# Mask fill of four of eight score banks moved to ScalarE, with a new order of work on VectorE, GpSimd and ScalarE

### Which function is being tuned?

```python
def xattn(x, cond):                      # 8 heads of 8 channels, window 16
    q = Wq @ x + bq; k = Wk @ cond + bk; v = Wv @ cond + bv
    k, v = pad(k, 8, 7), pad(v, 8, 7)    # along the positions
    k_win, v_win = k[:, :, idx], v[:, :, idx]      # idx = t + 0..15
    attn = softmax(einsum('bhdt,bhdtw->bhtw', qh, k_win) * hd ** -0.5)
    return Wo @ einsum('bhtw,bhdtw->bhdt', attn, v_win) + bo

x = x + xattn(layernorm(x), ctx)
W = (nibbles(qweight) - nibbles(qzeros)[g_idx]) * scales[g_idx]   # 512 x 512
x = x + (layernorm(x) @ W).astype(float16) + bias
```

### Which lines change?

Four of the eight banks of a step (0, 2, 5 and 6) get their successor's mask from ACT, which copies minus `window` into the bank in PSUM once the exponentials are out; PE then only adds its 24 products to it, and waits for the new semaphore `windowed` in place of `exped`. On the three other engines pieces move between slots or within them: on DVE the block-diagonal copies of v (`v_diagonals`), both turns of v, the last two rests of the probabilities and the moments of the next x; on ACT the layer norm of the next x, one slot earlier, and `take_out` ahead of the exponentials in slot 7; on POOL one of the two output additions and the half sums. In the first step q is laid out by quarters, so that the first scores wait for one quarter, and the dequantisation's shift and mask are one instruction.

```diff
@@ -51,6 +51,7 @@
 SUM_LAG, NORM_LAG = 2, 3
 TURN_LAG, REST_LAG, VALUE_LAG, TAKE_LAG = 4, 5, 6, 7
 S_BANKS = 2
+FILLED = (0, 2, 5, 6)
 ENDING = 5
 WARM = 2
 LAST_ON_BANK = {0: 6, 1: 7}
@@ -124,10 +125,10 @@
         xn = sb("xn", [P, PAIRS, T])
         q32 = sb("q32", [P, T])
         k32 = sb("k32", [P, T])
-        q_parts = sb("q_parts", [P, 2, PAIRS, 2, T // 2], F16)
+        q_parts = sb("q_parts", [P, 4, PAIRS, 2, T // 4], F16)
         k_parts = sb("k_parts", [P, 2, PAIRS, T], F16)
         k_diag = [sb(f"k_diag{i}", [P, PAIRS, 2, 2, TP], F16) for i in range(2)]
-        q_diag = sb("q_diag", [P, 2, PAIRS * 2 * NU // 2, H, QB], F16)
+        q_diag = sb("q_diag", [P, 4, PAIRS * 2 * NU // 4, H, QB], F16)
         v_pairs = sb("v_pairs", [P, 2, TP, 2], F16)
         v_parts = [sb(f"v_parts{i}", [P, 2, 2 * NU * KB], F16) for i in range(2)]
         v_diag = sb("v_diag", [P, 2, NU, H, NB, HD], F16)
...
@@ -387,10 +390,15 @@
                     sp.wait_ge(q_zeroed[half], 1)
                 else:
                     sp.wait_ge(scored, at.shift(-1).after(8, 4 * half + 3))
+                quarters_of_q(range(2 * half, 2 * half + 2), q_spread[half])
+
+            def quarters_of_q(some, signal):
+
+                rows = slice(some[0], some[-1] + 1)
                 for h in range(H):
-                    sp.dma_start(q_diag[h:P:H, half, :, h, :],
-                                 q_parts[h:P:H, half, :, :, :].rearrange("p q a (u t) -> p (q a u) t", t=QB)
-                                 ).then_inc(q_spread[half], 16)
+                    sp.dma_start(q_diag[h:P:H, rows, :, h, :].rearrange("p f u t -> p (f u) t"),
+                                 q_parts[h:P:H, rows, :, :, :].rearrange("p f q a (u t) -> p (f q a u) t", t=QB)
+                                 ).then_inc(signal, 16)
 
             def step(at, done2, done, cur, nxt):
                 more = at.k + 2 < STEPS
@@ -432,8 +440,11 @@
                 sp.dma_start(words[c], rows).then_inc(words_in, 16)
             sp.dma_start(bv_sb, bv.rearrange("(j e) -> j e", e=2).unsqueeze(0).broadcast_to([NB, 32, 2])
                          ).then_inc(bv_in, 16)
-            spread_q(Step(0, 0), 0)
+            sp.wait_ge(q_rest, 2)
+            sp.wait_ge(q_zeroed[0], 1)
+            quarters_of_q(range(0, 1), q_first)
             load_x(Step(0, 1))
+            quarters_of_q(range(1, 2), q_spread[0])
             spread_q(Step(0, 0), 1)
             load_c(Step(0, 1))
             sp.dma_start(bo_sb, twice(bo.unsqueeze(1))).then_inc(late_in, 16)
...
@@ -501,14 +512,15 @@
                 for s in slots:
                     if cur and not done and s == 2:
                         root(at.shift(1), mean_var, x_var, rstd, shift, x_rstd)
+                    for st, o in lagged_octet(s, SUM_LAG, cur, done, at):
+                        half_sums(st, o)
                     if cur and s == 6 and at.k + 2 < STEPS:
                         root(at.shift(2), mean_var, x_var, rstd, shift, x_rstd)
-                    for st, o in lagged_octet(s, SUM_LAG, cur, done, at):
-                        half_sums(st, o)
                     for st, o in lagged_octet(s, NORM_LAG, cur, done, at):
                         normalise(st, o)
+                    if done2 and nxt and s == 2:
+                        outputs(at.shift(-2), 0)
                     if done2 and nxt and s == 6:
-                        outputs(at.shift(-2), 0)
                         outputs(at.shift(-2), 1)
                     if done and s == 7:
                         root(at.shift(-1), mean_var2, x1_var, rstd2, shift2, x1_rstd)
...
@@ -642,6 +654,13 @@
                 act.activation(bank_of_probs(k),
                                ps_s[k % S_BANKS][:, :], ACT.Exp, scale=float(HD) ** -0.5).then_inc(exped, 1)
 
+            def window_bank(at, k):
+
+                act.wait_ge(exped, at.after(8, k))
+                act.activation(ps_s[k % S_BANKS][:, :].rearrange("p (c w) -> p c w", w=KB),
+                               window[:, :].unsqueeze(1).broadcast_to([P, 16, KB]),
+                               ACT.Copy, scale=-1.0).then_inc(windowed, 1)
+
             def main_of_probs(at, q):
                 act.wait_ge(turned, at.after(8, q))
                 if (at.k > 0 or q >= 2) and not (is_last(at) and q >= 6):
@@ -684,20 +703,27 @@
                         main_of_x2t(at.shift(-2), 1)
                     if done2 and s in (2, 3):
                         ffn_out(at.shift(-2), s - 2)
-                    if nxt and s == (0 if done else 2):
+                    if cur and not done and s == 2:
                         norm_x(at.shift(1))
+                    if cur and s == 7 and at.k + 2 < STEPS:
+                        norm_x(at.shift(2))
                     if nxt and s in (3, 4):
                         q_taken_out(at.shift(1), s - 3)
                     if nxt and s in (4, 5):
                         k_taken_out(at.shift(1), s - 4)
                     if nxt and s in (5, 6):
                         v_half_out(at.shift(1), s - 5)
+                    if cur and s == 7:
+                        take_out(at, 0)
                     if cur:
                         exp_bank(at, s)
                     for st, o in lagged_octet(s, TAKE_LAG, cur, done, at):
-                        take_out(st, o)
+                        if s < 7:
+                            take_out(st, o)
                     for st, q in lagged(s, TURN_LAG, cur, done, at):
                         main_of_probs(st, q)
+                    if cur and s in FILLED and (nxt or s + S_BANKS < SLOTS):
+                        window_bank(at, s)
                     if done and s == 7:
                         norm_x1(at.shift(-1), 0)
                         norm_x1(at.shift(-1), 1)
@@ -706,6 +732,8 @@
                 exp_bank(last, 5)
                 take_out(prev, 3)
                 main_of_probs(last, 1)
+                if 5 in FILLED:
+                    window_bank(last, 5)
                 exp_bank(last, 6)
                 main_of_probs(last, 2)
                 exp_bank(last, 7)
...
@@ -902,10 +930,8 @@
 
                 if c == 0:
                     dve.wait_ge(words_in, 16 * KC)
-                in_order(dequant, dve.tensor_tensor(words[c], words[c],
-                                                    shift_i[:, 0:1].broadcast_to([P, OUT_F]),
-                                                    ALU.logical_shift_right))
-                in_order(dequant, dve.tensor_scalar(words[c], words[c], 15, None, ALU.bitwise_and))
+                in_order(dequant, dve.tensor_scalar(words[c], words[c], shift_i[:, 0:1], 15,
+                                                    ALU.logical_shift_right, ALU.bitwise_and))
                 dve.wait_ge(spread, 2 * c + 1)
                 in_order(dequant, dve.tensor_tensor(lev_h, words[c], ps_t[c % 2][:, :], ALU.subtract))
                 dve.wait_ge(spread, 2 * c + 2)
@@ -915,34 +941,40 @@
                 for s in slots:
                     if cur:
                         maxima(at, s)
-                    if cur and not done and s in (0, 1, 4):
-                        dequantise((1, 2, None, None, 3)[s])
+                    if cur and not done and s < KC - 1:
+                        dequantise(s + 1)
                     if done2 and s == 1:
                         rest_of_x2t(at.shift(-2), 0)
                         rest_of_x2t(at.shift(-2), 1)
                     if cur and not done and s == 1:
                         moments_x(at.shift(1))
-                    if cur and s == (3 if done else 5) and at.k + 2 < STEPS:
+                    if cur and s == 5 and at.k + 2 < STEPS:
                         moments_x(at.shift(2))
-                    if cur and s == 5:
-                        v_diagonals(at, 1, range(0, 2))
-                    if nxt and s in (5, 6):
-                        rest_of_v(at.shift(1), s - 5)
+                    if nxt and s == 5:
+                        rest_of_v(at.shift(1), 0)
                     if done and s == 0:
-                        v_diagonals(at.shift(-1), 1, range(2, NB))
+                        v_diagonals(at.shift(-1), 1, range(1, 2))
+                        rest_of_probs(at.shift(-1), SLOTS - REST_LAG)
+                        v_diagonals(at.shift(-1), 1, range(2, 3))
                     if done and s == 1:
+                        rest_of_probs(at.shift(-1), SLOTS - REST_LAG + 1)
+                        v_diagonals(at.shift(-1), 1, range(3, NB))
+                    if done and s == 2:
+                        turn_v(at, 0)
                         turn_v(at, 1)
-                    if cur and s in (2, 4):
-                        v_diagonals(at, 0, range(s - 2, s))
+                    if cur and s in (3, 4):
+                        v_diagonals(at, 0, range(2 * s - 6, 2 * s - 4))
+                    for st, o in lagged_octet(s, SUM_LAG, cur, done, at):
+                        invert(st, o)
```

(54 more changed lines are left out.)

### Where does the old version spend its time?

How to read it: one execution, slowest core, us unless ns; L and a number is a source line. 1 busy time by engine, 2 the same in 40 slices (tenths; PEclk the granted TensorE clock), 3 DMA queues, 4 the chain that set the end, 5 groups by cost and what they waited for, 6 DMA issues and landing times.

```text
span 321.9 us, 9614 instructions
## 1 busy us (share of the span) xinstructions
PE 278.7 (87%) x3869; PEld 188.1 (58%) x3869; DVE 270.4 (84%) x500; ACT 209.1 (65%) x414; POOL 188.5 (59%) x158
## 2 busy tenths in 40 slices
PE   6848876889979998999899997999899789889874
PEld 2224545766566666774676666665677367776641
DVE  5699598997899689987998789959996789799774
ACT  4621472779396966787496939695778748655842
POOL 8700867468453796469845895389556965346120
PEclk9965597999999999999999999999999999999999
DMA  4796227622763076604671276306740537000212
GB/s 135 173 144 107 65 43 119 103 68 42 119 100 75 7 91 150 154 1 57 177 114 54 40 125 104 128 14 73 166 84 2 59 93 113 3 4 0 100 69 98
DMA packets 148421, 27.13 MB, mean 84 GB/s; under 512 B 135440, under 2 KB 139668, under 8 KB 148376
## 3 DMA queue, kind: packets, MB, share of 16 engines
q1 hardware_dynamic: 147512, 25.98, 41.6%
q10 hardware_dynamic: 864, 0.53, 0.8%
HBM read 13.91 MB, written 4.19 MB: 56 GB/s over the span
## 4 chain that ended last, share of the span: by engine, by line
PE 55%; DVE 34%; issue 5%; ACT 3%; ACTq 1%; POOL 1%; POOLq 0%; DVEq 0%
PE ps_o L1177 10%; PE ps_s L1134 9%; DVE v_diag L828 9%; PE ps_m L1196 7%; PE ps_m L1209 6%; PE ps_t L1159 5%; PE ps_m L1094 4%; PE ps_m L1102 4%; DVE pt L849 3%; DVE row_max L834 3%; PE ps_s L1144 3%; DVE v_parts L817 3%; PE ps_s L1126 3%; PE ps_m L1111 2%; DVE row_sum L840 2%
## 5 line engine op out<-in xcount | busy, mean ns | idle before, releaser
L497 POOL TENSOR_TENSOR probs<-probs,inv_sum 128x1024 f32<-128x1024 f32 x32 | 61.2, 1913 | 57.3 <-DVE inv_sum L845 57.3
L642 ACT ACTIVATE probs<-ps_s 128x512 f32<-128x512 f32 x64 | 38.3, 598 | 60.0 <-PE ps_s L1144 59.5
L1177 PEld LDWEIGHTS ps_o<-pt,v_diag 128*128 128x128 f16 x1488 | 49.7, 98 | 42.4 <-issue 25.2
L1177 PE MATMUL ps_o<-pt,v_diag 128*128 128x64 f16 x1488 | 53.9, 193 | 17.6 <-DVE pt L849 10.7
L828 DVE TENSOR_SCALAR v_diag<-v_parts,batch_of_row 128x2048 f16<-128x2048 f16 x64 | 57.9, 945 | 12.5 <-PE ps_o L1177 12.5
L1134 PEld LDWEIGHTS ps_s<-k_diag,q_diag 128*128 128x128 f16 x1536 | 57.2, 101 | 10.3 <-issue 2.7
L1134 PE MATMUL ps_s<-k_diag,q_diag 128*128 128x64 f16 x1536 | 58.9, 197 | 0.0
L834 DVE TENSOR_REDUCE row_max<-ps_s 128x16 bf16<-128x512 f32 x64 | 43.4, 678 | 14.9 <-PE ps_s L1134 14.8
L661 ACT ACTIVATE att<-ps_o 32x256 f32<-32x256 f32 x124 | 46.0, 371 | 2.9 <-PE ps_o L1177 1.8
L491 POOL TENSOR_TENSOR half_sum<-probs 128x512 f32<-128x512 f32 x32 | 41.9, 1308 | 6.6 <-ACT probs L642 6.5
L849 DVE TENSOR_TENSOR pt<-ps_t,pt 128x512 f16<-128x512 f32 x62 | 40.2, 649 | 0.0
(11 more groups left out here) (134 smaller groups left out, 419.5 us busy)
## 6 DMA issues: line engine op xcount, KB each, us to landing
x_sb<-in_x SPq DMA_DIRECT2D x8, 512.0 KB, 3.9
c_sb<-in_ctx SPq DMA_DIRECT2D x8, 512.0 KB, 4.2
q_diag<-q_parts SPq DMA_DIRECT2D x128, 32.0 KB, 2.5
xr_sb<-in_x SPq DMA_DIRECT2D x8, 512.0 KB, 4.0
k_diag<-k_parts SPq DMA_DIRECT2D x28, 128.0 KB, 2.4
result<-x SPq DMA_DIRECT2D x14, 256.0 KB, 2.6
x<-in_L_ffn_qweight SPq DMA_DIRECT2D x4, 256.0 KB, 4.5
k_diag<-k_parts ACTq DMA_DIRECT2D x4, 128.0 KB, 4.2
```

Source lines behind the costliest of these rows:

```text
L497: pool.tensor_tensor(src, src, inv_sum[:, o % 2, :].unsqueeze(2).broadcast_to([P, CELLS, KB]), ALU.mult).then_inc(normed, 1)
L642: act.activation(bank_of_probs(k), ps_s[k % S_BANKS][:, :], ACT.Exp, scale=float(HD) ** -0.5).then_inc(exped, 1)
L1177: last = pe.matmul(value_banks(at, q // 2)[:, q % 2, cell:cell + 64], v_diag[:, vp, 4 * q + j, half * HH:(half + 1) * HH, :, :] .rearrange ...
```

### How fast was the old version?

| what | value |
|---|---|
| time, median of 3 runs | 323.67 us (323.64 to 323.82) |
| profiled execution, its own time | 323.7 us |
| its span | 321.9 us |
| busy share of the span: PE / DVE / ACT / POOL | 87% / 84% / 65% / 59% |
| mean granted TensorE clock | 0.963 of full speed |
| mask products (line 1126) | 64, one wait of 2.8 us for the load of `q_diag` in the first step |
| ACT copy of a 128x512 f32 bank (line 650) | 598 ns mean |
| chain that ended last | PE 55%, DVE 34%, issue 5%, ACT 3% |

### Faster or slower?

Faster: a run takes 2.9% less time than it did.

The changed kernel took 314.20 us (median of 4 runs, 312.49 to 314.84) against 323.65 us (322.36 to 323.82): a ratio of 0.9708, 95% interval 0.9661 to 0.9755. The profiled execution is the shortest of the four, 312.49 us with a span of 310.7 us.

The account below looks back on a forecast made before the run. The prediction took TensorE to set the pace in the steady steps, its idle time mostly VectorE's fault. 323.7 - 6.8 (mask products) - 9 (order) - 1.5 (start) = 306.4, say 307 us, range 301 to 315 us.

Parts of the forecast that it names:

- The mask products: TensorE's chain: the fill takes off 31 mask products of 0.22 us each, 6.8 us gained, all on the path.
- The fills on ScalarE: ScalarE gets 31 fills of about 0.60 us, some 2.4 us a step, and has room for them.
- The rival: ScalarE's fills come late, TensorE waits, 18.6 us return, reordering gains nothing: about 335 us; slower by over 0.2% had 0.08.
- The order: Steady steps: v copies behind the slot they waited for, rests ahead of them; 9 of TensorE's 15.2 us waiting gained.
- the two waits that it named: TensorE's steady-stretch waits for VectorE: 9.9 us for the rests of the probabilities, 5.3 us for the rest of v.
- The start: First step: the 2.8 us wait for the layout of q shrinks and four VectorE instructions go, 1.5 us gained.

### Why the range held, and why the sum was 7 us too low

The forecast was 307 us in a range of 301 to 315 us, and the measured 314.20 us lies 0.8 us inside the upper end.

**The main cause** of the 2.9% is the new order of VectorE, GpSimd and ScalarE together with the new start, without the fill: with that order and start and all 64 mask products on TensorE the kernel took 313.85 us, with the fills 314.20 us, both 0.9708 of the time before. Five steady steps fell from 174.74 us to 166.19 us without the fills and 166.08 us with them.

**The mask products: the term that failed.** The prediction said that 31 products of 0.22 us leave TensorE, "so 6.8 us go, all of it on the path". They held TensorE for those 0.22 us, but their removal was worth 0.9 us in the old order (322.41 against 323.34 us) and nothing that could be measured in the new one. A chain that runs through a product says that the engine was busy then, not that the next thing would have come sooner. In the old order the values after one of the products waited 1.58 us for VectorE; with the product gone they waited 1.80 us. The two other places where the step gave its time back were the second product of k (0.21 us later) and the values of slot 2 (0.43 us). Without this term the sum is 313.2 us, a microsecond from what was measured.

**The fills on ScalarE: right.** At 603 ns each they were forecast at 0.60 us, and they made nothing slower that can be measured. The rival, late fills and about 335 us, did not come.

**The order: the size about right, the mechanism too simple.** The prediction counted 9 us from two moves on VectorE: the copies of v go behind the slot whose values they waited for, and the rests of the probabilities go ahead of them. The five steps gave 8.6 us without fills, for the most part by the two waits that it named: TensorE's distance to the values of slot 0 fell from 2.45 to 0.98 us and that to the output projection from 1.79 to 1.01 us, and 0.57 us came back as a new wait for the maxima. Another 1.0 us is the last of the five steps, which was that much longer than the others before, through copies of v beside GpSimd. But those moves do not do it by themselves. With the rests moved ahead of the residual alone the kernel took 322.40 us against 323.34 us, with the copies moved alone 327.35 us, with both 327.15 us, and with all of VectorE's new order but ScalarE and GpSimd as before 326.33 us. In the two runs with the copies moved the granted clock fell as well, to 0.50 for 3.4 us at a time behind TensorE's longer waits, but their steps at the full clock still took 35.3 and 35.9 us for the most part, against 34.7 us before. Each frees one wait and makes another: VectorE comes 2.38 us too early for ScalarE's v, or ScalarE stands 2.11 us ahead of a norm with another norm of 1.50 us and the exponentials behind it. Only with ScalarE's and GpSimd's new order as well (among them the norm of the next x one slot earlier and the half sums ahead of the root) did the step fall, from 35.5 to 33.2 us. The new start is absent from that run too; it lies ahead of the steady steps, except for the layout of q by quarters, which every step keeps and which was not tried alone. Nor were the moves on ScalarE and GpSimd tried one by one, so which of them is indispensable stays open. That the 9 us came out so nearly is in part luck, since the two moves from which they were counted, made alone, left the kernel slower (327.15 us).

**What holds the new step.** VectorE's work: with half of its copies of v left out from the second step on the kernel took 305.45 us, 32.4 us a step. Without these copies GpSimd, beside which they run, is busy 4.7 us less in five steps as well, so the run does not show how much is VectorE's own amount of work and how much the time that the two engines cost each other. The prediction had warned that a step of 32 us would fill VectorE to about 95%; it did not see that the copies would also get longer, so that VectorE is that full (157.15 of 166.08 us) at 33.2 us a step already. They took 945 ns on average and take 1153 ns, 14.5 us more in all: by the timelines 36 of the 64 took 0.70 to 0.75 us before, and 17 do now.

**The start.** Put at 1.5 us. Up to the first output projection of the second step the traces differ by 2.8 us without the fills (81.55 to 78.74 us) and 3.8 us with them; the wait of the first scores for q went from 2.8 to 1.0 us, but the next wait, for the first maxima, grew from 0.89 to 2.39 us, so that the second scores start only 0.66 us earlier. The traces also differ in the granted clock there: at 0.50, the 1.2 GHz level, for 20.5 us and again for 3.4 us before, for 17.1 us once in the changed kernel. Over all traces the old start reaches that projection at 79.41 to 81.55 us and the new one at 77.32 to 78.74 us, so what the new start itself is worth is not shown more closely than that. The end of the kernel, which the prediction left as it was, takes 1.2 us more.

**A wait that the change made.** The scores of the next step now wait for the load of k, 4.9 us in the whole trace. With q's loads issued ahead of k's, 0.8 us of it is left and the kernel takes 311.62 us, but the steady step stays at 33.1 us.

The Trainium skill, "Perfetto Trace Analysis", section "Optimization Strategies", says to look, when the matrix engine idles, at the engines that block it. The trace agrees for the waits, 15.2 us before and 3.7 us after, with the limit that moves aimed at single blockers changed the kernel here by between 0.3% faster and 1.5% slower.

### What carries over to other kernels?

Before counting an instruction's time as gain, look a few pieces ahead on the same engine for the next wait on another engine: what is removed in front of such a wait is added to it (0.22 us removed, 1.58 us became 1.80 us). When several engines work strictly in order and each is busy some 60% of the span or more, an order is one design: a good piece of it may lose by itself (here 1.0% to 1.5%), and an ablation tells what the whole needs, not what each piece gives. A quick test of what paces a step is to leave out some work of one engine and read the step, and then to repeat the change under test there; what else the omission relieves has to be looked at too (here GpSimd).

### What did the runs show of the hardware?

A copy of v (`v_diag`, 128x2048 f16 on VectorE) that runs beside GpSimd is longer by nearly the time that GpSimd still needs. In the changed kernel, VectorE first, then GpSimd:

```profile
186.83 0.74 DVE L856 TENSOR_SCALAR v_diag<-v_parts,batch_of_row 128x2048 f16<-128x2048 f16 x1
...
188.09 1.33 DVE L856 TENSOR_SCALAR v_diag<-v_parts,batch_of_row 128x2048 f16<-128x2048 f16 x1
```

```profile
187.58 1.29 POOL L502 TENSOR_TENSOR half_sum<-probs 128x512 f32<-128x512 f32 x1
```

The first took 0.74 us beside GpSimd's operations on 128x2 elements, the second 1.33 us, with 0.78 us of the half sum still to run. With VectorE's order alone a copy that began at 191.21 us, 0.13 us behind a normalisation of 1.91 us, took 2.33 us. GpSimd's subtraction for q grew too, from 1169 to 1512 ns, and fell back to 1254 ns with half of the copies left out. The Trainium skill, "SBUF — State Buffer", section "SBUF: two separate sides", says that the two engines share a pair of ports as an exclusive lock: between a GpSimd operation and a VectorE operation in a 2-port mode, or one with two SBUF inputs against a GpSimd operation that reads SBUF, the one that starts first keeps the pair for its whole instruction and the other is blocked. No trace shows the mode of these copies. The trace agrees roughly with blocking: 0.78 + 0.74 = 1.52 us against 1.33 us.

The issue of one load of q (32 KB) held the load queue for 0.67 us, so that eight of them in a row, the first of 1.06 us, delayed the next load by over 5 us.
